# Routing, experts and combining moved into the block of the conv-attention loop

## The diff under test

The three later blocks go. What they did is appended to each engine's list in the first block (`pe_tail`, `act_tail`, `dve_tail`, `sync_tail`, `pool_tail`).

- **Tables.** SP issues their loads once the last convolution is done, into buffers that then are free (`wring`, `stage`). `b2` is 64 KB now, `pick` 256 KB.
- **Flag.** PE, ACT and DVE load it before turn 8; the branch stays behind it.
- **Image 7's two normalisations** run on DVE (`Norm.vector`), but for the power, which stays on POOL (`root`).
- **Choice.** The eight largest are taken from the logits, and marked there; the mark becomes 1 or 0; one last step multiplies exponential, reciprocal and mark. For group 0 the same slots hold: largest, mark, mark to 0/1, reciprocal, product.
- **Pooling** has the probabilities as the stationary operand (32 columns) and 64 channels moving; a group's result is copied, turned once and spread.
- **Experts.** Transposes stand among the products of the first layer. The second layer accumulates such that its result has 128 columns instead of 512, so that `pick` takes 4 products instead of 16.
- **Combining.** The diagonal matrix goes: each image's four-fold strip of 32 rows is a product of its own, 64 in all, with `pm` stationary (32 rows x 128 columns). For images 2, 3, 6 and 7 PE first puts the tokens into PSUM through a product with the identity, adds to them, and ACT copies the sum out; DVE adds the other four. Stores are one for each image, 256 KB.

```diff
-        w1 = sb("w1", [C + 1, E, HID])
...
-        route(nc, dram, cst, psum, ln2, logits, pm, lhs, w1, w2, b2, pick, s_w, s_past)
-        mlp(nc, cst, psum, w1, w2, b2, pick, s_w, lhs, expert_out)
-        combine(nc, psum, tok, pm, expert_out, out)
...
         def pool_turn(pool, b):
-            if alive(b - 1):
+            if alive(b - 1) and b < B:
                 pool_norm(pool, b - 1, ONE + max(b - 2, 0))
-            if alive(b - 2):
-                pool_norm2(pool, b - 2, ONE + min(b, B))
+            if b == B:
+                norm.root(pool, B - 1)
+            if alive(b - 2) and b <= B:
+                pool_norm2(pool, b - 2, ONE + min(b, B - 1))
...
                 norm.sums(dve, tok[:, image(a)], a)
-            if stands(at, "squares", n):
+                if alone(a):
+                    norm.vector(dve, norm_late, tok[:, image(a)], u[:, a % 2, :, 1:], a, s["ln"], s["pv"],
+                                ONE + (a - 1) * (NT // 2), 1)
+            if stands(at, "squares", n) and not alone(a):
                 norm.squares(dve, a)
...
+        def load_experts(sync):
+            for name, dst in (("w1", w1), ("w2", w2), ("b2", b2), ("pick", pick)):
+                sync.dma_start(dst, dram[name]).then_inc(s_w, 16)
...
+            choice1.largest(dve)
+            choice1.mark(dve)
+            choice1.taken(dve)
+            choice1.share(dve)
+            choice1.keep(dve)
+            dve.wait_ge(r["tt"], 4)
+            dve.tensor_copy(takenT[:, 1, 4:NT, :].rearrange("p t q -> p (t q)"), psum[:, 3, :]).then_inc(r["tV"], 1)
...
+        def tokens_ahead(pe, b):
+            pe.matmul(psum[:, b, :], ident, tok[:, b].rearrange("p t c -> p (t c)"), start=True, stop=False,
+                      skip_group_check=True)
...
+                for t in range(NT):
+                    for k in range(GI):
+                        ins = pe.matmul(psum[E * k:E * k + E, 4 + g, 0:C], takenT[:, g, t, E * k:E * k + E],
+                                        ln2[:, g * GI + k, t, :], start=(t == 0), stop=(t == NT - 1))
...
+            for i in range(NI):
+                for j in range(STRIPS):
+                    e = STRIPS * i + j
+                    ins = pe.matmul(layer1[E * j:E * j + E, i, :], lhs[:, E * e:E * e + E], w1[:, e, :], start=True, stop=True)
...
+                if i % 2 == 1 and i > 2:
+                    hidden_turned(pe, i // 2 - 1)
+            tokens_ahead(pe, 2)
+            hidden_turned(pe, NI // 2 - 1)
...
+            tokens_ahead(pe, 6)
+            pe.wait_ge(r["out"], 1)
...
+            tokens_ahead(pe, 7)
+            pe.wait_ge(r["rows"], 1)
+            for g in range(NG):
+                for t in range(NT):
+                    for k in range(GI):
+                        b = g * GI + k
+                        ins = pe.matmul(psum[:, b, t * C:(t + 1) * C], pm[E * k:E * k + E, g, t * P:(t + 1) * P],
+                                        rows_out[E * k:E * k + E, g, :], start=(b in ON_DVE), stop=True, skip_group_check=True)
+                ins.then_inc(r["y"], 1)
...
+                sync.wait_ge(f["mm"], 2 * PIECES * B)
+                sync.wait_ge(f["w_ok"], K * NG4)
+                load_experts(sync)
+                unless_near(sync, flag_set(sync), sync_again)
+                sync_tail(sync)
...
-                for b in range(B + 1):
+                for b in range(B):
                     dve_turn(dve, b)
-                unless_near(dve, dve_again)
+                large = flag_set(dve)
+                dve_turn(dve, B)
+                unless_near(dve, large, dve_again)
+                dve_tail(dve)
...
+    def vector(self, dve, tmp, src, dst, b, done, free, uses, skip=0):
...
+        dve.wait_ge(self.s_var, b + 1)
+        dve.tensor_scalar(small[:, 2, :], small[:, 1, :], 1.0 / C, LN_EPS, ALU.mult, ALU.add).then_inc(self.s_eps, 1)
+        dve.wait_ge(self.s_rstd, b + 1)
+        dve.wait_ge(free, uses)
+        dve.tensor_tensor(dst, xc[:, :, skip:], spread(small[:, 2, :], C - skip), ALU.mult).then_inc(done, 1)
+    def root(self, pool, b):
+        pool.wait_ge(self.s_eps, b + 1)
+        pool.tensor_tensor(self.small[:, 2, :], self.small[:, 2, :], self.half, ALU.pow).then_inc(self.s_rstd, 1)
...
+    def largest(self, dve, run=0):
+        dve.max(self.top[:, :], self.logits).then_inc(self.s_top, 1)
+        dve.wait_ge(self.s_top, run + 1)
+        dve.tensor_scalar(self.nmx[:, :], self.top[:, 0:1], -1.0, None, ALU.mult).then_inc(self.s_mx, 1)
+    def mark(self, dve, run=0):
+        dve.match_replace(self.left, self.top[:, :], self.logits, LOWEST).then_inc(self.s_rep, 1)
+    def taken(self, dve, run=0):
+        dve.tensor_scalar(self.left, self.left, LOWEST / 2, None, ALU.is_lt).then_inc(self.s_flag, 1)
+    def keep(self, dve, run=0):
+        dve.scalar_tensor_tensor(self.pm, self.ex, self.tsum[:, 1:2], self.left, ALU.mult, ALU.mult
...
```

More of the change, by code:

```diff
@@ L32 @@
 NEG = -2.0 ** 43
+LOWEST = -2.0 ** 127
 ONE = 1
@@ L738, in dve_attention @@
                 norm2.sums(dve, tok[:, image(a)], a)
-            if stands(at, "squares2", n):
+                if alone(a):
+                    norm2.vector(dve, norm_late, tok[:, image(a)], ln2[:, image(a)], a, s["ln2"], s["xt2"], ONE + a)
+            if stands(at, "squares2", n) and not alone(a):
                 norm2.squares(dve, a)
@@ L763, in dve_choice @@
                 dve.wait_ge(s["lg_sb"], ONE + run * B + GI)
-                choice.largest(dve)
+                dve.wait_ge(f["mm"], 2 * PIECES * B)
+                choice.largest(dve, run)
             if step == 1:
-                choice.probabilities(dve, run)
+                choice.mark(dve, run)
             if step == 2:
-                choice.top_values(dve, run)
+                choice.taken(dve, run)
             if step == 3:
-                choice.mark(dve, run)
+                choice.share(dve, run)
             if step == 4:
@@ new lines, in convolve_and_attend, with expert_columns @@
+        rows_out = keys[:, 2 * C:4 * C].rearrange("p (g c) -> p g c", g=NG)
+        BLOCK = 4 * E + 2 * STRIPS
+        s_w = sem("s_w")
+        r = {n: sem("r_" + n) for n in "tt tT tV po pS pt pA pV h gelu t hT o out moved rows y xA xD stA stS pad".split()}
+        layer1 = psum[:, 0:4, :].rearrange("p a q -> p (a q)").rearrange("p (i q) -> p i q", i=NI)
+        ON_ACT, ON_DVE = (2, 3, 6, 7), (0, 1, 4, 5)
+        out_tok = out.rearrange("b (t r) w c -> (r w) b t c", r=BR)
+        def expert_columns(i2, part, width):
+            return lhs[part, i2 * 4 * STRIPS * E:i2 * 4 * STRIPS * E + 4 * BLOCK].rearrange(
+                "c (i s) -> c i s", s=BLOCK)[:, :, 0:STRIPS * E].rearrange("c i (j k) -> c i j k", k=E)[:, :, :, width]
@@ new lines, in sync_tail, with hidden_turned @@
+        def sync_tail(sync):
+            for k, b in enumerate(ON_DVE):
+                sync.wait_ge(r["xD"], k + 1)
+                sync.dma_start(out_tok[:, b], tok[:, b]).then_inc(r["stS"], 16)
+            sync.wait_ge(r["stS"], 16 * len(ON_DVE))
+        def hidden_turned(pe, n):
+            pe.wait_ge(r["gelu"], n + 1)
+            for i in (2 * n, 2 * n + 1):
+                for f in range(2):
+                    m = 2 * i + f
+                    ins = pe.transpose(psum[:, 4 + m // 4, m % 4 * P:(m % 4 + 1) * P], h_sb[:, i, f * P:(f + 1) * P], ident)
+            ins.then_inc(r["t"], 1)
@@ L1297, in _ @@
                 pe.wait_ge(s_asb, 1)
-                for b in range(B + 1):
+                for b in range(B):
                     pe_turn(pe, b)
-                unless_near(pe, pe_again)
+                large = flag_set(pe)
+                pe_turn(pe, B)
+                unless_near(pe, large, pe_again)
+                pe_tail(pe)
 class Norm:
@@ L1630, in lay_out @@
     strips = P // E
-    shift = E - strips
-    pick = np.zeros((P, NG, P + shift), np.float32)
-    for g in range(NG):
-        for u in range(GI):
-            for j in range(strips):
-                pick[E * j + g * GI + u, g, E * u + j + shift] = 1.0
+    pick = np.zeros((P, NG, 2, P), np.float32)
+    b2 = np.zeros((P, 2, C), np.float32)
+    for e in range(E):
+        i2, i4, j = e // (4 * strips), e // strips % 4, e % strips
+        for b in range(B):
+            pick[E * j + B * i4 + b, b // GI, i2, E * (b % GI) + e] = 1.0
+            b2[E * j + B * i4 + b, i2] = w2[e, HID]
     return {
```

351 lines of the change are left out of this document (146 added, 205 removed).

## What the kernel has to compute

```python
logits = einsum('bsd,ed->bse', x, gate_w) + gate_b
probs = softmax(logits, axis=1)                 # over the 1024 tokens of an image
vals, idx = top_k(probs.transpose(0, 2, 1), 8)  # each expert keeps 8 tokens of each image
pooled = einsum('bked,bke->bed', gathered, topv)          # one vector for each image and expert
h = gelu(einsum('ebd,edh->ebh', [pooled, 1], weight1), approximate=False)   # 65 -> 256
out = einsum('ebh,eho->ebo', [h, 1], weight2)             # 257 -> 64
outputs = outputs.at[..., flat_idx].add(out * topv)       # back to the chosen tokens
```

## Baseline

| what | value |
|---|---|
| runs shown | 531.0, 536.21, 537.15 us, median 536.21 |
| the profiled execution | 530.36 us, span 528.5 us, mean granted clock of TensorE 0.911 |
| busy, share of the span | PE 82%, PEld 58%, DVE 60%, ACT 52%, POOL 30% |
| transfers | 75.10 MB, mean 142 GB/s |

### Its profile

The page is one execution under the profiler, slowest core; times in us unless marked ns, Lnnn a source line. Parts: engine busy times, 40 slices in busy tenths (PEclk is TensorE's granted clock), DMA queues, the critical chain, the costliest instruction groups (busy, mean ns, idle before and its releaser), DMA issues. The chain is left out here.

```text
span 528.5 us, 13355 instructions
## 1 busy us (share of the span) xinstructions
PE 434.7 (82%) x5651; PEld 305.6 (58%) x5651; DVE 315.6 (60%) x446; ACT 276.1 (52%) x457; POOL 158.7 (30%) x113
## 2 busy tenths in 40 slices
PE   2413966899999999999999999999989959627585
PEld 1202745576766677676667767766766634506364
DVE  3205645856886888587768858775875455204034
ACT  1133544358666756765685667577746615412200
POOL 3500003500842374074419415540331060031000
PEclk9955987799999999999999999999999997955589
DMA  9759977947887596769478685958660000009307
GB/s 237 139 125 222 215 162 176 224 109 171 204 179 175 128 212 137 173 160 225 105 169 201 155 190 134 220 112 190 158 148 2 1 0 1 2 6 200 155 1 159
DMA packets 31953, 75.10 MB, mean 142 GB/s; under 512 B 21581, under 2 KB 23437, under 8 KB 25549
## 3 DMA queue, kind: packets, MB, share of 16 engines
q1 hardware_dynamic: 27006, 72.16, 60.5%
q10 hardware_dynamic: 4880, 2.01, 1.5%
HBM read 65.04 MB, written 7.01 MB: 136 GB/s over the span
## 5 line engine op out<-in xcount | busy, mean ns | idle before, releaser
L782 DVE TENSOR_TENSOR wring<-stage 96x640 f32<-96x640 f32 x192 | 162.3, 890 | 38.9 <-ACT stage L637 32.8
L986 PE MATMUL psum<-wring,zring 96*64 96x160 f32 (+4 forms) x1728 | 130.6, 294 | 3.3 <-DVE wring L782 3.0
L986 PEld LDWEIGHTS psum<-wring,zring 96*64 96x64 f32 x1728 | 106.3, 141 | 27.6 <-issue 22.3
L747 DVE TENSOR_REDUCE negmax<-psum 128x1 f32<-128x256 f32 (+3 forms) x64 | 52.6, 821 | 46.4 <-PE psum L866 45.7
L953 PE MATMUL psum<-kern,img 64*32 64x192 f32 x1536 | 59.0, 344 | 25.3 <-ACT wA L1248 17.1
L644 ACT ACTIVATE zring<-psum 96x768 f32<-96x768 f32 x64 | 51.3, 802 | 31.3 <-PE psum L953 31.2
L682 ACT ACTIVATE prob<-psum,negmax 128x256 f32<-128x256 f32 (+3 forms) x64 | 50.5, 789 | 26.1 <-DVE negmax L747 25.2
L663 ACT ACTIVATE pT<-psum 128x512 f32<-128x512 f32 (+2 forms) x96 | 46.1, 485 | 30.7 <-PE psum L881 30.6
L953 PEld LDWEIGHTS psum<-kern,img 64*32 64x32 f32 x1536 | 29.9, 110 | 45.7 <-ACT wA L1248 17.4
L866 PE MATMUL psum<-keys,asked 64*128 64x128 f32 (+3 forms) x240 | 52.9, 483 | 3.8 <-DVE asked L743 3.8
L254 POOL TENSOR_SCALAR gs<-gs 64x1 f32<-64x1 f32 x8 | 2.3, 285 | 172.5 <-DVE gs L246 172.5
(11 more groups left out here) (120 smaller groups left out, 509.1 us busy)
## 6 DMA issues: line engine op xcount, KB each, us to landing
stage<-near SPq DMA_DIRECT2D x192, 288.0 KB, 5.6
w<-in_w SPq DMA_DIRECT2D x1, 2080.0 KB
tok<-in_x SPq DMA_DIRECT2D x8, 256.0 KB, 6.0
img<-img SPq DMA_DIRECT2D x8, 256.0 KB, 3.3
images<-img SPq DMA_DIRECT2D x8, 256.0 KB, 3.9
w<-in_w SPq DMA_DIRECT2D x1, 2048.0 KB
near<-tents SPq DMA_DIRECT2D x32, 45.0 KB
shifts<-offT SPq DMA_DIRECT2D x8, 128.0 KB, 6.6
```

Source lines behind the costliest of these rows:

```text
L747: dve.tensor_reduce(negmax[:, t:t + 1], wide(t, a), AX.XY, ALU.max, negate=True).then_inc(s["mx"], 1)
L782: dve.tensor_tensor(rows[:, ky, :, place], stage[0:KX, q % STG, ky, 1:, :], stage[0:KX, q % STG, ky, 0, :].unsqueeze(1).to_broadcast([KX, ...
L986: ins = pe.matmul(psum[C * e:C * e + C, 2 + half, (lo % 16) * W:(lo % 16 + n) * W], zring[0:KX, q % ZRING, i % 2 * 2 + e, ky * C:(ky + 1) ...
```

## Measured

Change in run time: -3.9%.

The new kernel takes 513.67 us (median of four executions; with a fifth on record, 511.38 to 525.1) against 533.64 us for the one before (531.0 to 537.15): ratio 0.9608, 95% interval 0.9531 to 0.9685. That is faster by 3.9%, and 1.33 us under the lower end of the range.

What follows compares the result with a forecast made beforehand. The prediction took one serial chain from 461 us, then the stores, as the bound. Its terms, 0.8 + 0.4 - 1.4 - 10.45 + 2.6 = -8.05, gave 522.3 us from 530.36; it forecast 525, range 515 to 533.

Steps and rivals of the forecast that it cites:

- step 5: Experts: first layer at 1.2 GHz, then 2.4 GHz from the second layer on; 18.9 us up to the final products.
- the sum: All step terms added: -8.05 us on the profiled execution of 530.36, giving an execution of 522.3 us.
- rival A: TensorE's clock rises early, with the transposes among the first expert products: -4.9 us, 517.4; chance 0.29.
- Step 6: Combining: 64 final products with 128 weight loads take 7.3 us; first expert product to first store +2.6 us.
- rival D: Final products' weight loads go one by one at the lower clock: 548 us, +3.4%; chance 0.04.
- Step 4: Barrier, choice, pooling and tables: logits to first expert product 12.4 us instead of 22.85, so -10.45.
- Step 3: Image 7's second normalisation, moved to DVE: 5.2 us instead of 6.59, all on the path, so -1.4.
- Step 2: Image 7's first normalisation and group 0's choice, on DVE: delays image 6's share, +0.4 us.
- Step 1: Flag loaded before the last turn by PE, ACT and DVE: +0.8 us, between 0 and 2.74.
- The stores: From first store to end they stay the bound: 11.56 us as before, so 0.
- Setting the forecast halfway to the median: Time put at 525, since the old kernel's median, 536.21, lies 5.85 us above its profiled execution.

Runs made afterwards that it cites:

- the runs with the four waits open and filled: New kernel with fifteen extra unread TensorE products: ratio 0.9639; the same plus four short ones in the waits of group 1's pooling and first expert product: 510.73 us.
- denser extra products: New kernel plus fifteen TensorE products whose results nobody reads, around image 7's end and the routing: 512.97 to 515.86 us, ratio 0.9639.

## Review

### Why the prediction was wrong

**The clock, in step 5, is the step that failed.** I took 1.2 GHz for the first 13.3 us of the experts "as now". That happens, but it is the rarer way: five of 13 executions, and those five, 520.9 to 525.1, lie around the sum's 522.3. That the first profiled one took 525.1, the forecast to 0.1, is luck: its loop came 5.66 us later, which no step foresaw. In the other eight, going by their lengths, it is rival A, which I gave 0.29, and the rise comes from further ahead than I put it, in the routing: the stretch from the first expert product to the first store took 15.55 us instead of 21.71 to 21.94, so 6.2 to 6.4 us less, where A had 4.9. The range's lower end had A and the loads abreast in it; what it lacked is the rise in the routing, 11.04 against 12.46 there. My argument against A was that today's routing ran at 0.50 throughout. In the new kernel it rose there in the first profile (0.93 from 486 to 490) and in the first group's, and not in the later profile of the second group; no run shows why. What the change does is shown by its undoing: with the tables late the clock rose too (0.92), and fell in the wait of 10.13 us. The Trainium skill (TensorE: Matmul & The Clock Gate, A second HAM failure mode: psum-queue depth-cycling) tells of another kernel in which short idle times between groups of products came often enough that the clock went to and fro between its two levels. The profiles of the runs with the four waits open and filled agree (0.50 in the first layer against 1.00), the first group's, with the waits open and 1.00, does not.

**Step 6, the final products, was mis-sized.** I took 7.3 us for 128 loads, from L915's two row halves; they took 3.80, four abreast, the end that I had only kept for the range. Group 0 was ready at 2.08 instead of 3.65, so the first store came 1.6 earlier. Loads one by one, as in rival D and in the 14.6 us that the prediction sets beside the 7.3, came only with the other loop order (17.89). The Trainium skill (TensorE: Matmul & The Clock Gate, Part 3: Packing small matmuls — row/col tiling) says that loads overlap with running products only where the row groups differ; the exchanged loops agree, 0.081 against 0.030.

**Step 5 apart from the clock** held where the clock was low: up to the second layer 12.75 (489.35 to 502.10) against 13.3, from there to the final products 6.48 against 5.6. In the second group the whole stretch is +1.25 against +2.6, the final products being most of the difference.

**Step 4** held at the clock that it assumed: 12.46 against 12.4 where the clock stayed at 0.50, and 11.60 and 11.04 where it rose. The choice took 4.75 (5.0 foreseen), the pooling's loads 1.69 (1.75), and group 1's part runs faster where the clock has risen (pooling 1.10 instead of 1.94). The tables were hidden as said; taking that away shows it, and shows that I priced it too low: behind the wait the clock was lost too.

**Step 3** was -1.4, measured -1.70 in the stretch and 1.50 there when both normalisations were undone. **Step 2** was +0.4: image 6's share (L753, now L755) still comes 9.89 us after the score pass, as in the earlier trace rows, so 0. **Step 1** was +0.8: between the two score passes of that turn 5.30 instead of 4.93, +0.4, and less time than before lies between the logits and the first transpose (0.60 to 1.19 against 2.74). With the flag behind the turn it is 1.91, so by these rows moving the flag costs 0.4 and gives back 0.7 to 1.3; what took the 0.8 between 1.91 and 2.74, the barrier or the block's start, no run separates.

**The stores** were unchanged, as said: 11.77 and 11.91 against 11.56. Setting the forecast halfway to the median was not borne out: the profiled execution of the kernel before (530.36) was the quickest of the first runs, but no slower one has a profile, so where they lose time isn't shown, and the new kernel's first group lies 16 to 19 us below it.

What stays open: the clock is recorded through the tail only in profiles, so that each execution of the second group had a low clock in its first layer is inferred from its length. The mean granted clock of a whole execution doesn't sort the 13, since it has the loop in it (from 40 to 60 us the clock was 0.57 in the 523.07 us execution and 1.00 in the 514.5 us one): 0.890 to 0.932 in the second group, 0.923 to 0.956 in the first. The four waits alone don't decide it either. The first group's profile has them and kept 1.00:

```profile
482.00:484.00 2.00, 1.13 (x66) 0.97 (x64) 0.69 (x1) 0.36 (x1) 0.00 (x0) 1.00 0.03 8
484.00:486.00 2.00, 1.06 (x24) 0.60 (x17) 0.35 (x2) 1.51 (x2) 0.00 (x0) 1.00 0.00 0
```

TensorE is busy there for 2.19 of 4 us, as it is in the first profile of the second group (2.19 from 486 to 490), where the clock fell.

### What to carry to other kernels

When a change removes a long wait, price the clock of what follows anew: the granted clock of the old trace belongs to the old wait. Where a tail of small steps follows full work, look at TensorE's busy share in the waits ahead of the longest stretch of products, and fill or remove them before tuning that stretch. Order products of few rows so that neighbours in the queue lie in different row groups; here the other order took 17.89 us instead of 3.80.

### What the runs showed of the hardware

- 32-row loads of weights with their products, in four row groups (and PSUM banks) in turn: 0.030 us each at 2.4 GHz; in one row group after the other: 0.081 at 2.4 GHz, 0.150 at 1.2.
- With the same instructions the first expert layer ran at 1.2 or 2.4 GHz in different executions: 45.45 and 46.07, or 38.36 us from the logits to the end.
- The clock fell to 0.50 in the middle of the first layer, with TensorE busy for 2.00 of 2 us there, behind 4 us in which it was busy for 2.20 (denser extra products). With the waits filled (3.75 of 4 us) it stayed at 1.00.
